# Two buffers for the split keys of a cross-attention, and its context load issued from ScalarE

## The chip, the cores and the metric

One core of a Trainium2 chip runs the whole program. The time is the device time of one execution in microseconds (us). Three executions of the kernel before gave 2511.39, 2504.19 and 2509.62 us, with a median of 2509.62 us. The profiled execution is a fourth one.

## The reference

A two-layer gated decoder over 32 batches of 56 queries with 128 channels. Each layer attends to a context of 1500 keys per batch and then runs a feed-forward part (in layer 0 a self-attention and a mixture of experts, in layer 1 a mixture of experts). The two cross-attentions are what matters here:

```python
q = query @ qw + qb; k = ctx @ kw + kb; v = ctx @ vw + vb        # 16 heads of 8 channels
att = softmax(where(mask, q @ k.T / sqrt(8), -inf))              # 56 x 1500 per head and batch
x = x + tanh(gate) * ((att @ v) @ ow + ob)
```

Layer 0 has a mask of 32 x 56 x 1500, layer 1 has none. All is float32.

## The kernel before

The program is a row of phases with a barrier between them. `xattn_phase` (L251) runs twice: as the masked phase (roughly 70 to 1010 us of the span) and as the unmasked one (roughly 1390 to 2260 us). Each goes through 32 batches, one after the other; batch b lives in slot s = b % 2 of every double-buffered tile. The engines run their own programs and meet through semaphores. `over_batches` (L367) writes the first and the last pair of batches out and puts the others in a loop; TensorE (PE) has all 32 written out.

**Keys.** A key must enter the bf16 matmuls with about the accuracy of float32. So the keys of a batch (C = 128 channels x 1500, in three thirds u of 500) are projected by PE in float32 into the PSUM bank `m0_ps` (`keys`, L511), and then split into three bf16 parts in the tile `kpart`:

- ScalarE (ACT) writes part 0, `take_keys` (L724, L731);
- VectorE (DVE) writes bank minus part 0 into `krest`, `rest_of_keys` (L848, L853), and so frees the bank for the next third;
- GpSimd (POOL) writes parts 1 and 2 out of `krest`, `split_keys` (L460, L465 and L467);
- SyncE (SP) then copies the parts by DMA from `kpart` into `kpack`, where six of every eight partitions carry one part each: `pack_keys` (L404, L406), six DMAs of 187.5 KB for each half of the heads.

`kpart` has one buffer, `kpack` two. ACT may therefore overwrite `kpart` only when both halves of the batch before have been copied: `take_keys(b + 1, 0)` waits for both `kpack_dma[s]` semaphores (L727 to L730).

**A batch** has eight steps t, one for each pair of heads. PE (L612) does, in every step, three row scores (`row_scores`, L547, whose maxima DVE takes), the key scores of an earlier pair (`key_scores`, L559) and the weighted values of a still earlier one (`weigh`, L583). Between them stand, in a fixed order: the three thirds of the keys of batch b + 1 in steps 0, 1 and 2 (third u waits for the `krest` of third u - 1, L624 and L627), the values of batch b in steps 1, 3 and 4, and in step 4 `turn_maxima` and in step 5 `place_queries`. ACT (L763) takes, in step 0, the first third of the keys, then the exponentials of an earlier pair (`exps`, L715), then the maxima (`take_maxima`, L743). In step 4 it takes the last third of the values (L769), the exponentials, and the maxima of the first half.

**SP's queue** (L424) has in batch b, in this order: wait until POOL has split the keys of b + 1; pack half 0; wait until the values of batch b are done (PE, step 4); load the context of batch b + 2, 750 KB, into the slot just read (`load_context`, L394, L395); wait until the key scores of batch b - 1 are done (also step 4); pack half 1; and in the masked phase load two masks, one after a wait for the end of the batch. PE waits for the context in step 0 of the next batch (L619) and for the two halves of `kpack` in steps 0 and 4 of it (L553).

```python
sp.wait_ge(k2_ready, SB * (b + 2)); pack_keys(1 - s, 0)            # L430
sp.wait_ge(v_done, SB * (b + 1));   load_context(b + 2, s)         # L433
sp.wait_ge(t_done, 2 * PAIRS * b);  pack_keys(1 - s, 1)            # L437
```

Of the kernel before, what the change touches and what calls it, by code (L numbers as in the profile page):

```python
# [17 lines left out]
BF16 = mybir.dt.bfloat16  # L18
ALU = mybir.AluOpType
ACT = mybir.ActivationFunctionType  # L20
AX = mybir.AxisListType

C = 128
T = 56
KEYS = 1500
# [7 lines left out]
SB = 3  # L33
SW = KEYS // SB
# [7 lines left out]
SLOTS = len(Q_PART)  # L42
# [208 lines left out]
def xattn_phase(nc, res, w, now, mask, ph):  # L251
# [14 lines left out]
    with ExitStack() as ctx:  # L266
# [5 lines left out]
        wq, wk, wv, wo = (now["t"][name] for name in ("wq", "wk", "wv", "wo"))  # L272
        bias = now["t"]["bias"]
        ctxT = now["t"]["ctxT"]
        kpart = sb("kpart", [C, 3, KEYS], BF16)
        krest = sb("krest", [C, SB, SW])
        kpack = sb("kpack", [C, 2, PAIRS, KEYS], BF16)
        qpack = sb("qpack", [C, 2, PAIRS, 2, QW], BF16)
# [112 lines left out]

        @block.sync
        def _(sp):
            def load_context(b, s):  # L394
                sp.dma_start(ctxT[:, s, :], w["ctxT"][bass.ds(b, 1), :, :].rearrange("a c k -> (a c) k")).then_inc(ctx_dma[s], 16)  # L395

            def load_mask(b, s):
                for half in range(2):
                    sp.dma_start(maskb[half * QW:half * QW + T, s, :], mask[bass.ds(b, 1), :, :].rearrange("a q k -> (a q) k")).then_inc(mask_dma[s], 16)

            def load_maskT(b):
                sp.dma_start(maskT[:, :, :], w["maskT"][bass.ds(b, 1), :, :, :].rearrange("a k j q -> (a k) j q")).then_inc(maskT_dma, 16)

            def pack_keys(s, half):  # L404
                for x in PACK_ORDER:
                    sp.dma_start(kpack[x:C:8, s, half * HALF:(half + 1) * HALF, :],  # L406
                                 kpart[half * C // 2:(half + 1) * C // 2, K_PART[x - 2], :]).then_inc(kpack_dma[s][half], 16)

            if masked:
                load_maskT(0)  # L410
            sp.wait_ge(set_up, SETUPS)
            for x in range(2):
                for s in range(2):
                    sp.dma_start(kpack[x:C:8, s, :, :], ones[:, :]).then_inc(ones_dma, 16)
            if masked:
                load_mask(0, 0)
                load_mask(1, 1)
                sp.wait_ge(pen0_ready, 1)
                load_maskT(1)
            sp.wait_ge(k2_ready, SB)  # L420
            pack_keys(0, 0)
            pack_keys(0, 1)

            def batch(i, s, first, last):  # L424
                b = 2 * i + s
                final_pair = isinstance(i, int) and i == B // 2 - 1
                if not last:


                    sp.wait_ge(k2_ready, SB * (b + 2))  # L430
                    pack_keys(1 - s, 0)
                if not final_pair:
                    sp.wait_ge(v_done, SB * (b + 1))  # L433
                    load_context(b + 2, s)
                if not last:
                    if not first:
                        sp.wait_ge(t_done, 2 * PAIRS * b)  # L437
                    pack_keys(1 - s, 1)
                if not final_pair:
                    if masked:  # L440
                        sp.wait_ge(pen0_ready, b + 2)
                        load_maskT(b + 2)
                        sp.wait_ge(s_taken, THIRDS * (b + 1))
                        load_mask(b + 2, s)

            over_batches(sp, batch)

        @block.gpsimd
        def _(pool):
            pool.memset(ones[:, :], 1.0).then_inc(set_up, 1)  # L450
            pool.memset(zero[:, :], 0.0).then_inc(set_up, 1)
            pool.memset(qpack[:, :, :, :, :], 0.0).then_inc(set_up, 1)
            if masked:
                pool.memset(maskb[:, :, :].bitcast(F32), 0.0).then_inc(set_up, 1)
            pool.memset(vx[:, :, :, :, 2 * DH:32], 0.0).then_inc(set_up, 1)
            pool.wait_ge(set_up, SETUPS - 1)
            pool.memset(vx[:, :, :, :, 2 * DH:2 * DH + 1], 1.0).then_inc(set_up, 1)
            pool.wait_ge(set_up, SETUPS)

            def split_keys(b):  # L460

                for u in range(SB):
                    cols = slice(u * SW, (u + 1) * SW)
                    pool.wait_ge(krest_ready, SB * b + u + 1)
                    pool.tensor_tensor(kpart[:, 1, cols], krest[:, u, :], zero[:, 0:1].to_broadcast([C, SW]), ALU.add).then_inc(k1_ready, 1)  # L465
                    pool.wait_ge(k1_ready, SB * b + u + 1)
                    pool.tensor_tensor(kpart[:, 2, cols], krest[:, u, :], kpart[:, 1, cols], ALU.subtract).then_inc(k2_ready, 1)  # L467

            def make_mask(i, s, early_one):
                if not early_one:  # L470
                    pool.wait_ge(mask_ready, 2 * i + s)
                pool.wait_ge(mask_dma[s], 32 * (i + 1))
                pool.tensor_tensor(pool_carrier[:, 0:1], zero[:, :], zero[:, :], ALU.add)
                pool.tensor_scalar(maskb[:, s, :].bitcast(F32), maskb[:, s, :], 0.0, MASKED, ALU.is_equal, ALU.mult).then_inc(mask_ready, 1)  # L474

            def make_pen0(b):
                if not (isinstance(b, int) and b == 0):
                    pool.wait_ge(pen_ready, b)
                pool.wait_ge(maskT_dma, 16 * (b + 1))
                pool.tensor_tensor(pool_carrier[:, 1:2], zero[:, :], zero[:, :], ALU.add)  # L480
                pool.tensor_scalar(pen0[:, :, :], maskT[:, :, :], 0.0, MASKED, ALU.is_equal, ALU.mult).then_inc(pen0_ready, 1)

            def make_pen(b, s, free):
                pool.wait_ge(live_ready, b + 1)
                if free is not None:
                    pool.wait_ge(t_done, free)
                pool.tensor_tensor(pen[:, s, :, :], pen0[:, :, :], live[:, :].unsqueeze(1).to_broadcast([C, KCH, T]), ALU.mult).then_inc(pen_ready, 1)

            def batch(i, s, first, last):
                b = 2 * i + s  # L490
                if not last:
                    split_keys(b + 1)
                    if masked:
                        pool.wait_ge(mpart_ready, 2 * b + 1)
                        make_pen(b + 1, 1 - s, None if first else 2 * PAIRS * b)
                        make_mask(i + s, 1 - s, False)
                        if not (isinstance(i, int) and i == B // 2 - 1):
                            make_pen0(b + 2)

            if masked:  # L500
                make_pen0(0)
            split_keys(0)
            if masked:
                make_mask(0, 0, True)
                make_pen(0, 0, None)
                make_pen0(1)
            over_batches(pool, batch)
# [206 lines left out]
        def _(act):  # L714
# [6 lines left out]
                act.wait_ge(t_done, 2 * n + 2)  # L721
                act.activation(pT[:, t % 2, 2 * TB * ROWS:], sT_ps[:, 2, 0:TB * ROWS], ACT.Exp).then_inc(p_ready, 1)  # L722

            def take_keys(b, u, before):  # L724

                act.wait_ge(k_done, SB * b + u + 1)
                if u == 0 and before is not None:  # L727
                    s, count = before
                    for half in range(2):
                        act.wait_ge(kpack_dma[s][half], count)  # L730
                act.activation(kpart[:, 0, u * SW:(u + 1) * SW], m0_ps[:, 0:SW], ACT.Identity, bias=bias[:, 1:2]).then_inc(k0_ready, 1)  # L731

            def take_values(b, s, u):
                act.wait_ge(v_done, SB * b + u + 1)
# [28 lines left out]
            def batch(i, s, first, last):  # L763
                b = 2 * i + s
                for t in range(PAIRS):
                    if t < SB and not last:
                        take_keys(b + 1, t, (s, 16 * SLOTS * (i + 1)))
                    if t == 3 or t == 4:
                        take_values(b, s, t - 2)  # L769
                    if t == 5 and not last:  # L770
# [7 lines left out]
                    if t == 1:  # L778
                        if not first:
                            take_pv(b - 1, 0)  # L780
                        take_values(b, s, 0)
                    if t == 4:
                        take_maxima(b, s, 0)
                    if t == 5 and not first:
                        take_pv(b - 1, 1)
# [8 lines left out]
                act.wait_ge(q32_ready, n + 1)  # L794
                act.activation(qpart[:, 0, cols], q32[:, cols], ACT.Copy).then_inc(q0_ready, 1)
            for u in range(SB):
                take_keys(0, u, None)
            for n in range(N):
                cols = slice(n * W, (n + 1) * W)
                act.wait_ge(qrest_ready, n + 1)  # L800
# [16 lines left out]
        def _(dve):  # L817
# [27 lines left out]
                dve.wait_ge(mcast_ready, n)  # L845
                dve.tensor_tensor(mpart[:, cols, 1], nmax[:, :], mpart[:, cols, 0], ALU.subtract).then_inc(mpart_ready, 1)

            def rest_of_keys(b, u):  # L848

                dve.wait_ge(k0_ready, SB * b + u + 1)  # L850
                if not (isinstance(b, int) and b == 0):
                    dve.wait_ge(k2_ready, SB * (b - 1) + u + 1)
                dve.scalar_tensor_tensor(krest[:, u, :], m0_ps[:, 0:SW], bias[:, 1:2], kpart[:, 0, u * SW:(u + 1) * SW], ALU.add, ALU.subtract).then_inc(krest_ready, 1)  # L853

            def find_live(b):

# [18 lines left out]
            def batch(i, s, first, last):  # L875
                b = 2 * i + s
                for t in range(PAIRS):
                    for k in range(SB):
# [1 line left out]
                        if k == 0 and t % HALF == 0 and not (first and t == 0):  # L880
                            split_maxima(b - 1 if t == 0 else b, 1 if t == 0 else 0)
                        if k == 1 and t < SB and not last:
                            rest_of_keys(b + 1, t)
                        if k == 1 and t == 6 and not first:
                            normalise(b - 1)
                        if k == 0 and t == 7 and not first:
# [12 lines left out]
                dve.wait_ge(q0_ready, n + 1)  # L899
                dve.tensor_tensor(q32[:, cols], q32[:, cols], qpart[:, 0, cols], ALU.subtract).then_inc(qrest_ready, 1)  # L900
            for u in range(SB):
                rest_of_keys(0, u)
            for n in range(N):
                cols = slice(n * W, (n + 1) * W)
                dve.wait_ge(qrest_ready, n + 1)
# [883 lines left out]
```

## Time and profile before

| | |
|---|---|
| median of three executions | 2509.62 us |
| the profiled execution's own time | 2509.46 us |
| its span, first to last instruction | 2507.7 us |
| mean granted TensorE clock | 0.952 |
| PE busy | 2267.9 us, 90% |
| DVE busy | 1529.9 us, 61% |
| ACT busy | 1351.8 us, 54% |
| POOL busy | 819.9 us, 33% |

The span covers all phases; the two cross-attentions fill some 1800 us of it. Busy is a share of the span, and a matmul's end is modelled. PEld is the loading of weights, which runs beside PE. In the tables of waits a row says which instruction waited, what ended its wait, how long in total, how often, and the longest.

### The profile page before, as it was taken

The page shows a single profiled execution, that of the slowest core. Times are in us where ns is not written, and L with a number is a line of the kernel's source. Part 1 is how long each engine was busy: PE and PEld are TensorE (multiplying, and loading weights), DVE is VectorE, ACT ScalarE, POOL GpSimd, SP SyncE. Part 2 cuts the span into 40 slices and gives each one's busy share as a digit, 9 for nine tenths or more (in the row PEclk, how much of TensorE's full clock was granted, in tenths as well). Part 3 has the DMA queues.
Part 4 walks back from the last instruction along what each step waited for, and adds up shares of the span by engine and source line. Part 5 has one row for each costly group of instructions (what it writes and reads, how often), then busy time and mean ns, then how long its engine had stood idle before and what let it go on. Part 6 is the DMA issues. An engine that isn't in the chain of part 4 may idle for free. (4 is left out here: it accounts for less than half of the span.)

```text
span 2507.7 us, 77402 instructions
## 1 busy us (share of the span) xinstructions
PE 2267.9 (90%) x30996; PEld 1570.3 (63%) x30996; DVE 1529.9 (61%) x4479; ACT 1351.8 (54%) x2346; POOL 819.9 (33%) x686
## 2 busy tenths in 40 slices
PE   4899999999999999799696898898889898897998
PEld 2576677767767777588543666666666666664554
DVE  3676666667766666377445666666667666673222
ACT  1466666666666666323222666666666666664443
POOL 4455555555555553055103222222222222210000
PEclk7999999999999999799686999999999999998999
DMA  5555555656555554100003454444544444431000
GB/s 154 129 143 136 133 132 140 145 145 147 143 140 132 133 138 98 31 1 0 17 1 91 118 120 110 100 106 111 124 108 100 112 121 114 102 88 68 1 0 15
DMA packets 86930, 247.46 MB, mean 99 GB/s; under 512 B 17488, under 2 KB 19344, under 8 KB 86288
## 3 DMA queue, kind: packets, MB, share of 16 engines
q1 hardware_dynamic: 86672, 243.43, 39.7%
q8 instruction: 234, 3.83, 0.7%
q14 instruction: 24, 0.20, 0.0%
HBM read 91.92 MB, written 0.92 MB: 37 GB/s over the span
## 5 line engine op out<-in xcount | busy, mean ns | idle before, releaser
L828 DVE CUSTOM_DVE_ANT_0 p_scratch<-p_row_ps,p_maskb 128x500 f32<-128x500 f32 x768 | 503.1, 674 | 253.3 <-issue 244.4
L830 DVE TENSOR_REDUCE p_mxp<-p_row_ps 128x1 f32<-128x500 f32 x768 | 495.7, 674 | 203.6 <-PE p_row_ps L556 202.8
L579 PEld LDWEIGHTS p_sT_ps<-p_qpack,p_kpack 128*128 128x128 bf16 (+1 forms) x6144 | 444.1, 101 | 219.5 <-issue 59.1
L556 PE MATMUL p_row_ps<-p_kpack,p_qpack 128*128 128x500 bf16 x1536 | 552.3, 384 | 30.5 <-DVE p_mxp L830 14.4
L579 PE MATMUL p_sT_ps<-p_qpack,p_kpack 128*128 128x112 bf16 (+1 forms) x6144 | 554.5, 215 | 5.0 <-ACT p_qpack L748 2.1
L720 ACT ACTIVATE p_pT<-p_sT_ps 128x896 f32<-128x896 f32 x512 | 468.4, 915 | 59.1 <-PE p_sT_ps L579 52.4
L465 POOL TENSOR_TENSOR p_kpart<-p_krest,p_zero 128x500 bf16<-128x500 f32 x192 | 196.6, 1024 | 723.8 <-DVE p_krest L853 723.5
L595 PE MATMUL p_pv_ps<-p_pT,p_vx 128*32 128x112 f32 (+1 forms) x12288 | 409.2, 265 | 4.8 <-issue 3.9
L595 PEld LDWEIGHTS p_pv_ps<-p_pT,p_vx 128*32 128x32 f32 (+1 forms) x12288 | 289.1, 111 | 47.6 <-issue 6.9
L512 PE MATMUL p_m_ps<-x_ctxT,x_wk 128*128 128x500 f32 x384 | 211.4, 634 | 98.1 <-DVE p_krest L853 84.7
L575 PE MATMUL p_sT_ps<-p_pen,identb 128*128 128x448 bf16 (+2 forms) x1024 | 285.2, 307 | 3.2 <-ACT p_qpack L748 1.9
L731 ACT ACTIVATE p_kpart<-p_m_ps,x_bias 128x500 bf16<-128x500 f32 x192 | 130.0, 677 | 278.4 <-DMA p_kpack<-p_kpart 215.1
L722 ACT ACTIVATE p_pT<-p_sT_ps 128x448 f32<-128x448 f32 x512 | 278.6, 544 | 0.2 <-PE p_sT_ps L579 0.2
L556 PEld LDWEIGHTS p_row_ps<-p_kpack,p_qpack 128*128 128x128 bf16 x1536 | 135.9, 100 | 149.7 <-issue 67.9
L735 ACT ACTIVATE p_vx<-p_m_ps 128x512 f32<-128x512 f32 x192 | 114.6, 597 | 209.4 <-PE p_m_ps L518 209.4
L467 POOL TENSOR_TENSOR p_kpart<-p_krest,p_kpart 128x500 bf16<-128x500 f32 x192 | 218.7, 1139 | 15.1
L518 PEld LDWEIGHTS p_m_ps<-x_wv,x_ctxT 128*128 128x128 f32 (+1 forms) x1536 | 204.0, 192 | 15.8 <-issue 0.5
L853 DVE SCALAR_TENSOR_TENSOR p_krest<-p_m_ps,x_bias,p_kpart 128x500 f32<-128x500 f32 x192 | 140.9, 734 | 106.4 <-ACT p_kpart L731 106.0
L518 PE MATMUL p_m_ps<-x_wv,x_ctxT 128*128 128x128 f32 (+1 forms) x1536 | 204.9, 277 | 0.0
L474 POOL TENSOR_SCALAR p_maskb<-p_maskb 128x1500 f32<-128x1500 int32 x32 | 168.2, 5257 | 0.0
L512 PEld LDWEIGHTS p_m_ps<-x_ctxT,x_wk 128*128 128x128 f32 x384 | 68.2, 195 | 128.8 <-DVE p_krest L853 104.0
L1262 ACT ACTIVATE p_hs<-p_h_ps,e_b 128x448 f32<-128x448 f32 x128 | 80.9, 633 | 105.0 <-PE p_h_ps L1229 94.0
(208 smaller groups left out, 2518.6 us busy)
## 6 DMA issues: line engine op xcount, KB each, us to landing
p_kpack<-p_kpart SPq DMA_DIRECT2D x768, 187.5 KB, 4.7
x_ctxT<-in_ctxT SPq DMA_DIRECT2D x60, 750.0 KB, 8.5
p_maskb<-in_mask SPq DMA_DIRECT2D x64, 328.1 KB
p_maskT<-in_maskT SPq DMA_DIRECT2D x32, 336.0 KB, 8.1
e_w<-in_w SPq DMA_DIRECT2D x2, 2048.0 KB, 11.1
x_ctxT<-in_ctxT SPq DMA_DIRECT2D x2, 1500.0 KB, 6.1
p_kpack<-p_ones SPq DMA_DIRECT2D x8, 375.0 KB, 5.9
p_qsel<-in_qsel SPq DMA_DIRECT2D x1, 1536.0 KB, 6.6
```

The source lines that it names most:

```text
L465: pool.tensor_tensor(kpart[:, 1, cols], krest[:, u, :], zero[:, 0:1].to_broadcast([C, SW]), ALU.add).then_inc(k1_ready, 1)
L467: pool.tensor_tensor(kpart[:, 2, cols], krest[:, u, :], kpart[:, 1, cols], ALU.subtract).then_inc(k2_ready, 1)
L512: pe.matmul(m0_ps[:, 0:SW], wk[:, :], ctxT[:, s, u * SW:(u + 1) * SW], start=True, stop=True).then_inc(k_done, 1)
L518: mm = pe.matmul(m1_ps[0:m, jj * C:(jj + 1) * C], ctxT[:, s, j * KC:j * KC + m], wv[:, :], start=True, stop=True)
L556: pe.matmul(row_ps[:, (SB * t + k) % 2, 0:SW], qpack[:, s, t, :, :].rearrange("x h q -> x (h q)"), kpack[:, s, t, k * SW:(k + 1) * SW], st ...
L575: pe.matmul(sT_ps[0:m, k, c0:c0 + len(group) * ROWS].rearrange("x (j h q) -> x j h q", h=2, q=T), res["identb"][:, 0:m], pen[:, s, j0:j0 + ...
L579: mm = pe.matmul(sT_ps[0:m, k, c:c + ROWS].rearrange("x (h q) -> x h q", q=T), kpack[:, s, t, j * KC:j * KC + m], qpack[:, s, t, :, 0:T], ...
L595: mm = pe.matmul(pv_ps[32 * g:32 * g + 32, (t % HALF) * ROWS:(t % HALF + 1) * ROWS], vx[0:m, s, j, t, :], pT[0:m, t % 2, j * ROWS:(j + 1) ...
L720: act.activation(pT[:, t % 2, 0:2 * TB * ROWS].rearrange("p (k w) -> p k w", k=2), sT_ps[:, 0:2, 0:TB * ROWS], ACT.Exp).then_inc(p_ready, 1)
L722: act.activation(pT[:, t % 2, 2 * TB * ROWS:], sT_ps[:, 2, 0:TB * ROWS], ACT.Exp).then_inc(p_ready, 1)
L828: dve.tensor_tensor_reduce(scratch[:, turn, :], bank, maskb[:, s, k * SW:(k + 1) * SW].bitcast(F32), 1.0, -3.0e38, ALU.add, ALU.max, mxp[: ...
L830: dve.tensor_reduce(mxp[:, t, k:k + 1], bank, AX.X, ALU.max).then_inc(s_taken, 1)
```

## The change

`kpart` gets a second buffer, by the slot of the batch, so that `take_keys(b + 1)` waits for the packing of batch b - 1 instead of that of batch b. The load of the context leaves SP's queue and stands in ACT's, in step 4 after the exponentials and before `take_maxima`. There it waits for the same values; ACT has waited for them already when it takes their last third in the same step. SP's order is then: pack half 0, wait for the key scores, pack half 1, masks.

```diff
-        kpart = sb("kpart", [C, 3, KEYS], BF16)
+        kpart = sb("kpart", [C, 2, 3, KEYS], BF16)
@@ SP
-                if not final_pair:
-                    sp.wait_ge(v_done, SB * (b + 1))
-                    load_context(b + 2, s)
-                if not last:
                     if not first:
                         sp.wait_ge(t_done, 2 * PAIRS * b)
                     pack_keys(1 - s, 1)
@@ ACT
-            def take_keys(b, u, before):
+            def take_keys(b, s, u, packed):
                 act.wait_ge(k_done, SB * b + u + 1)
-                if u == 0 and before is not None:
-                    s, count = before
+                if u == 0 and packed is not None:
                     for half in range(2):
-                        act.wait_ge(kpack_dma[s][half], count)
+                        act.wait_ge(kpack_dma[s][half], packed)
+            def load_context(b, s):
+                act.wait_ge(v_done, SB * (b - 1))
+                act.dma_start(ctxT[:, s, :], w["ctxT"][bass.ds(b, 1), :, :].rearrange("a c k -> (a c) k")).then_inc(ctx_dma[s], 16)
@@ ACT, batch
-                        take_keys(b + 1, t, (s, 16 * SLOTS * (i + 1)))
+                        take_keys(b + 1, 1 - s, t, None if first else 16 * SLOTS * (i + s))
...
                     if t == 4:
+                        if not (isinstance(i, int) and i == B // 2 - 1):
+                            load_context(b + 2, s)
                         take_maxima(b, s, 0)
```

The other edits of the diff add the slot index to `kpart` in `pack_keys`, `split_keys`, `take_keys` and `rest_of_keys`.

## Rows read from the trace of the kernel before

**Rows 1.** The page, part 1: busy time, share of the span, instructions.
```profile
PE 2267.9 (90%) x30996; PEld 1570.3 (63%) x30996; DVE 1529.9 (61%) x4479; ACT 1351.8 (54%) x2346; POOL 819.9 (33%) x686
```

**Rows 2.** Busy time by stretch, masked and unmasked; last: PEclk, DMA share, GB/s.
```profile
80.00:1020.00 940.00, 917.76 (x14539) 655.72 (x14531) 639.16 (x2759) 586.85 (x1010) 481.84 (x333) 1.00 0.56 135
1400.00:2240.00 840.00, 758.10 (x12419) 538.42 (x12421) 573.09 (x1073) 535.60 (x953) 191.22 (x178) 0.98 0.45 111
```

**Rows 3.** Waits of the unmasked phase: us in total, times, longest.
```profile
ACT p_kpart L731 <- DMA p_kpack<-p_kpart: 123.0, 30, 6.3
PEld p_m_ps L512 <- DVE p_krest L853: 66.6, 30, 3.4
PE p_m_ps L512 <- DVE p_krest L853: 57.9, 30, 3.2
PE p_m_ps L512 <- DMA x_ctxT<-in_ctxT: 11.6, 19, 2.1
```

**Rows 4.** Waits of the masked phase.
```profile
ACT p_kpart L731 <- DMA p_kpack<-p_kpart: 71.8, 30, 7.4
...
PE p_m_ps L512 <- DVE p_krest L853: 13.9, 19, 2.9
```

**Rows 5.** Timeline, unmasked, steps 0 and 1: start us, us, instruction, idle before.
```profile
1702.57 1.11 PE L512 MATMUL p_m_ps<-x_ctxT,x_wk 128*128 128x500 f32 x2 [0.15 <-DMA x_ctxT<-in_ctxT]
...
1704.32 0.68 DVE L830 TENSOR_REDUCE p_mxp<-p_row_ps 128x1 f32<-128x500 f32 x1 [0.49 <-PE p_row_ps L556]
...
1705.64 0.38 PE L556 MATMUL p_row_ps<-p_kpack,p_qpack 128*128 128x500 bf16 x1
1706.41 0.68 ACT L731 ACTIVATE p_kpart<-p_m_ps,x_bias 128x500 bf16<-128x500 f32 x1 [3.77 <-DMA p_kpack<-p_kpart]
...
1707.22 0.74 DVE L853 SCALAR_TENSOR_TENSOR p_krest<-p_m_ps,x_bias,p_kpart 128x500 f32<-128x500 f32 x1 [2.22 <-ACT p_kpart L731]
...
1708.01 2.03 PE L512 MATMUL p_m_ps<-x_ctxT,x_wk 128*128 128x500 f32 x2 [1.99 <-DVE p_krest L853]
```

**Rows 6.** Busy time by stretch, just behind that stall; eighth: PEclk.
```profile
1708.00:1711.40 3.40, 3.39 (x19) 1.90 (x23) 1.28 (x3) 2.13 (x5) 2.15 (x2) 0.54 0.02 5
```

**Rows 7.** The context load, whole span: issue in ns min/median/max, us to landing.
```profile
L395 SPq DMA_DIRECT2D x_ctxT<-in_ctxT x60: 362/706/1629, 82.1 to 2204.6; - x60
...
DMA to landing us min/median/max: 5.5/8.5/9.5
```

**Rows 8.** Timeline, unmasked, step 4: ACT and PE.
```profile
1721.58 0.55 ACT L722 ACTIVATE p_pT<-p_sT_ps 128x448 f32<-128x448 f32 x1
...
1722.33 0.72 ACT L748 ACTIVATE p_qpack<-p_m_ps 2x224 bf16<-2x224 f32 x2 [0.19 <-PE p_m_ps L544]
...
1723.10 0.57 PE L579 MATMUL p_sT_ps<-p_qpack,p_kpack 128*128 128x112 bf16 x8
```

**Rows 9.** Timeline, masked, step 4: ACT and PE.
```profile
528.91 0.54 ACT L722 ACTIVATE p_pT<-p_sT_ps 128x448 f32<-128x448 f32 x1
...
529.93 0.72 ACT L748 ACTIVATE p_qpack<-p_m_ps 2x224 bf16<-2x224 f32 x2 [0.48 <-PE p_m_ps L544]
...
530.71 0.36 PE L575 MATMUL p_sT_ps<-p_pen,identb 128*128 128x448 bf16 x1
```

**Rows 10.** Timeline of SP in the same unmasked batch.
```profile
1718.70 5.23 SPq L406 DMA_DIRECT2D p_kpack<-p_kpart  x6
1724.20 0.51 SPq L395 DMA_DIRECT2D x_ctxT<-in_ctxT  x1
```

**Rows 11.** Timeline, unmasked, start of the next batch.
```profile
1730.91 0.37 PE L556 MATMUL p_row_ps<-p_kpack,p_qpack 128*128 128x500 bf16 x1
...
1732.11 1.11 PE L512 MATMUL p_m_ps<-x_ctxT,x_wk 128*128 128x500 f32 x2 [0.82 <-DMA x_ctxT<-in_ctxT]
```

**Rows 12.** Busy time by stretch; the last two: share of the DMA engines, GB/s.
```profile
1727.00:1731.00 4.00, 3.61 (x84) 2.63 (x75) 3.13 (x7) 2.19 (x4) 0.00 (x0) 1.00 0.94 249
```

**Rows 13.** The pack DMAs of the unmasked phase (L406): us from issue to landing.
```profile
DMA to landing us min/median/max: 2.8/4.7/9.2
```

More of the change, by code:

```diff
@@ L393, in _ @@
         def _(sp):
-            def load_context(b, s):
-                sp.dma_start(ctxT[:, s, :], w["ctxT"][bass.ds(b, 1), :, :].rearrange("a c k -> (a c) k")).then_inc(ctx_dma[s], 16)
             def load_mask(b, s):
@@ L406, in pack_keys @@
                     sp.dma_start(kpack[x:C:8, s, half * HALF:(half + 1) * HALF, :],
-                                 kpart[half * C // 2:(half + 1) * C // 2, K_PART[x - 2], :]).then_inc(kpack_dma[s][half], 16)
+                                 kpart[half * C // 2:(half + 1) * C // 2, s, K_PART[x - 2], :]).then_inc(kpack_dma[s][half], 16)
             if masked:
@@ L438, in batch @@
                     pack_keys(1 - s, 1)
[L439 to L444, printed above, removed]
+                if masked and not final_pair:
+                    sp.wait_ge(pen0_ready, b + 2)
+                    load_maskT(b + 2)
+                    sp.wait_ge(s_taken, THIRDS * (b + 1))
+                    load_mask(b + 2, s)
             over_batches(sp, batch)
@@ L458, in _, with split_keys @@
             pool.wait_ge(set_up, SETUPS)
-            def split_keys(b):
+            def split_keys(b, s):
                 for u in range(SB):
@@ L464, in split_keys @@
                     pool.wait_ge(krest_ready, SB * b + u + 1)
-                    pool.tensor_tensor(kpart[:, 1, cols], krest[:, u, :], zero[:, 0:1].to_broadcast([C, SW]), ALU.add).then_inc(k1_ready, 1)
+                    pool.tensor_tensor(kpart[:, s, 1, cols], krest[:, u, :], zero[:, 0:1].to_broadcast([C, SW]), ALU.add).then_inc(k1_ready, 1)
                     pool.wait_ge(k1_ready, SB * b + u + 1)
-                    pool.tensor_tensor(kpart[:, 2, cols], krest[:, u, :], kpart[:, 1, cols], ALU.subtract).then_inc(k2_ready, 1)
+                    pool.tensor_tensor(kpart[:, s, 2, cols], krest[:, u, :], kpart[:, s, 1, cols], ALU.subtract).then_inc(k2_ready, 1)
             def make_mask(i, s, early_one):
@@ L491, in batch @@
                 if not last:
-                    split_keys(b + 1)
+                    split_keys(b + 1, 1 - s)
                     if masked:
@@ L501, in _ @@
                 make_pen0(0)
-            split_keys(0)
+            split_keys(0, 0)
             if masked:
@@ L722, in exps @@
                 act.activation(pT[:, t % 2, 2 * TB * ROWS:], sT_ps[:, 2, 0:TB * ROWS], ACT.Exp).then_inc(p_ready, 1)
-            def take_keys(b, u, before):
+            def take_keys(b, s, u, packed):
                 act.wait_ge(k_done, SB * b + u + 1)
-                if u == 0 and before is not None:
-                    s, count = before
+                if u == 0 and packed is not None:
                     for half in range(2):
-                        act.wait_ge(kpack_dma[s][half], count)
-                act.activation(kpart[:, 0, u * SW:(u + 1) * SW], m0_ps[:, 0:SW], ACT.Identity, bias=bias[:, 1:2]).then_inc(k0_ready, 1)
+                        act.wait_ge(kpack_dma[s][half], packed)
+                act.activation(kpart[:, s, 0, u * SW:(u + 1) * SW], m0_ps[:, 0:SW], ACT.Identity, bias=bias[:, 1:2]).then_inc(k0_ready, 1)
+            def load_context(b, s):
+                act.wait_ge(v_done, SB * (b - 1))
+                act.dma_start(ctxT[:, s, :], w["ctxT"][bass.ds(b, 1), :, :].rearrange("a c k -> (a c) k")).then_inc(ctx_dma[s], 16)
             def take_values(b, s, u):
@@ L796, in _ @@
             for u in range(SB):
-                take_keys(0, u, None)
+                take_keys(0, 0, u, None)
             for n in range(N):
@@ L846, in split_maxima, with rest_of_keys @@
                 dve.tensor_tensor(mpart[:, cols, 1], nmax[:, :], mpart[:, cols, 0], ALU.subtract).then_inc(mpart_ready, 1)
-            def rest_of_keys(b, u):
+            def rest_of_keys(b, s, u):
                 dve.wait_ge(k0_ready, SB * b + u + 1)
@@ L852, in rest_of_keys @@
                     dve.wait_ge(k2_ready, SB * (b - 1) + u + 1)
-                dve.scalar_tensor_tensor(krest[:, u, :], m0_ps[:, 0:SW], bias[:, 1:2], kpart[:, 0, u * SW:(u + 1) * SW], ALU.add, ALU.subtract).then_inc(krest_ready, 1)
+                dve.scalar_tensor_tensor(krest[:, u, :], m0_ps[:, 0:SW], bias[:, 1:2], kpart[:, s, 0, u * SW:(u + 1) * SW], ALU.add, ALU.subtract).then_inc(krest_ready, 1)
             def find_live(b):
@@ L882, in batch @@
                         if k == 1 and t < SB and not last:
-                            rest_of_keys(b + 1, t)
+                            rest_of_keys(b + 1, 1 - s, t)
                         if k == 1 and t == 6 and not first:
@@ L901, in _ @@
             for u in range(SB):
-                rest_of_keys(0, u)
+                rest_of_keys(0, 0, u)
             for n in range(N):
```

## The prediction, written before the changed kernel ran

> **What bounds the kernel now.** I read the page's busy times first, then busy time by stretch, then the waits of each phase, and last the timeline of one batch. PE is busy 90% of the span, DVE 61%, ACT 54% [rows 1], so PE is the engine whose idle time counts. By stretch the two cross-attentions differ [rows 2]: in the masked one PE is busy 917.8 of 940 us, in the unmasked one 758.1 of 840 us, with a mean granted clock of 0.98 instead of 1.00. So 22 us of PE's time are idle in the first and 82 us in the second, and that is about all that this change can win beside the clock.
>
> The waits say where the 82 us are [rows 3]. PE waits 57.9 us, once in each of 30 batches, for `krest` ahead of the second third of the keys, and ACT's L731, from which `krest` is made, waits 123.0 us for the pack DMAs. It is one chain: pack DMA, ACT part 0, DVE rest, PE. The timeline of one batch shows it [rows 5]: PE ends its row score at 1706.02 and could start the keys, but ACT got to part 0 only at 1706.41 (3.77 us idle, until the last pack landed), DVE's rest ran from 1707.22 to 1707.96, and PE went on at 1708.01, 1.99 us late. In the masked phase the chain exists too, with 71.8 us of wait in ACT, but PE's share of it is 13.9 us in 19 batches [rows 4]: its steps are longer, and the wait mostly fits in them. A further 11.6 us of the unmasked phase are PE waiting for the context itself, 19 times [rows 3].
>
> **The change part by part.**
>
> *Second buffer of `kpart`.* ACT's part 0 no longer waits for the pack of the current batch but for one a whole batch older, which is over. What is late next? In the batch of [rows 5] PE's first third of the keys ends at 1703.68; ACT writes part 0 until about 1704.4. DVE comes to `krest` behind its score L830, which ends at 1705.00, and needs 0.74 us, so `krest` is there at 1705.74. PE wants it at 1706.02 [rows 5]. That is 0.28 us of slack: DVE's place in its own queue is the next limit, and it just fits. So I count the whole PE wait on `krest` as gone: 57.9 us unmasked [rows 3] and 13.9 us masked [rows 4]. The bounds: PEld's wait for the same thing is 66.6 us [rows 3], so at most some 9 us more; if the slack of 0.28 us were missed by as much again in each of 30 batches, 8 us less. I take PE's own numbers, since the 1.99 us of the timeline is what PE lost there. ACT's other work behind L731 (exponentials, maxima) moves forward with it and can't become late by this.
>
> *The clock behind the stall.* Just behind the stall PE was granted 0.54 over 3.4 us [rows 6], that is almost all of it at the lower level, 1.2 GHz, and the keys took 2.03 us there [rows 5]. PE had been idle 1.99 us before the clock fell. A mean of 0.98 over 840 us [rows 2] is 4% of the time at half clock, 34 us, in which a bound PE loses half: 17 us. The masked phase, with shorter stalls, stays at 1.00. I expect the falls to go with the stalls and take 17 us; bounds 0 (they have another cause) and 25 us (the mean is rounded, 0.97 would be 50 us at half clock).
>
> *The context load out of SP's queue.* SP has six packs (5.23 us of issuing), the context (0.51 us) and six packs again [rows 10]. The context was issued at 1724.20 because the packs of half 0 stand ahead of it, and PE waited 0.82 us for it at 1732.11 [rows 11]. On ACT it comes behind L722, which ends at 1722.13 [rows 8]: 2.1 us sooner. PE's waits for it were 2.1 us at most, 11.6 us in total [rows 3]; I take all 11.6 as gone. The bounds: 11.6 gained; or, if sharing the DMA engines with the packs makes it land later by as much as it starts sooner, nothing. Half 1 of the packs starts some 0.6 us sooner and is not wanted before step 4 of the next batch, so it is worth nothing. The longer cover of the masks' loads in the masked phase is no term either: SP's queue gets shorter by one issue in each batch and nothing is added to it.
>
> *The issue on ACT.* ACT has issued no DMA so far. On SP the same load takes 362 to 1629 ns, median 706 [rows 7]; I take 0.70 us, and a semaphore wait that is already met. It stands ahead of `take_maxima`, for which PE's key scores of step 5 wait, and behind it are ACT's copies of the queries and the next exponentials. Unmasked [rows 8]: ACT is free at 1722.13 and L748 starts at 1722.33, which covers 0.20 us; L748 ends at 1723.05 and PE starts at 1723.10, another 0.05. So PE gets 0.70 - 0.25 = 0.45 us later, times 30 batches, 13.5 us. Masked [rows 9]: free at 529.45, L748 at 529.93 to 530.65, PE at 530.71, so 0.48 + 0.06 are covered and 0.16 us are left, times 30, 4.8 us. Together 18.3 us. At 362 ns it is 0.11 x 30 = 3 us; at 1629 ns it is 1.38 x 30 + 1.09 x 30 = 74 us.
>
> *Sum.* 57.9 + 13.9 + 17 + 11.6 - 18.3 = 82.1 us. The profiled execution took 2509.46 us around a span of 2507.7, and the median is 2509.62, so I take it from the median: 2509.6 - 82.1 = 2427.5, say 2428 us.
>
> The Trainium skill, "DMA: Bandwidth & Descriptors", section "Issuing engines are not separate DMA queues", says that DMAs from any engine end up on the same 16 DMA engines and interleave, and that issuing from several saves only the sequencer's time. The trace agrees that the engines are full at this place: a share of 0.94 at 249 GB/s [rows 12]. By that rule the second queue gives the context no bandwidth of its own, and what it gains the packs of half 0 lose. That is the first rival; the sum is not changed by it.
>
> **The rivals.**
>
> *Half 0 late.* The context enters at 1722.1 instead of behind all of half 0, so up to its whole 0.77 MB goes ahead of half 0's last packets: 0.77 MB at 249 GB/s [rows 12] is 3.1 us. The last of half 0 is issued at about 1723.2 (1718.70 + 5/6 of 5.23 + issue) and with the median landing of 4.7 us [rows 13] is there at 1727.9; plus 3.1 is 1731.0. PE wants it at 1730.91 [rows 11]. On the median that is 0.1 us, but single landings go up to 9.2 us, and if the packs land 1 us late in each unmasked batch, this costs 30 us: 2458 us. For it: the DMA engines are full there. Against: the packs move on their share in the meantime. In the masked phase the context is issued at 529.4, after the packs of half 0, and some 9 us are left. Chance 0.13.
>
> *Dear issue on ACT.* SP's own issues of this load spread from 362 to 1629 ns [rows 7]. If ACT's load behaves like the slowest of its kind, 1.63 us, the cost is 74 us and the gain 26: 2483 us. Between this and the forecast lies 2455. Chance 0.12.
>
> *Slower than before: ACT held while SP issues its six packs.* ACT's load comes at 1722.1, in the middle of SP's half 0, which is issued until 1723.9 [rows 10], with half 1 right behind it. If the two queues' issues are served one burst after the other, ACT stands still for about one burst of 5.2 us [rows 10], with the maxima, the queries and the exponentials behind it, and PE with them: (5.2 - 0.25) x 30 + (5.2 - 0.54) x 30 = 288 us against 100 gained: 2698 us. It decides the sign from an issue of 2.1 us on (100 us over 60 batches, 1.67 us, plus the mean cover of 0.4). Against: the slowest context issue in 60 is 1.63 us, though SP's queue was full there too [rows 7]. Chance 0.05.
>
> *No gain: the wait moves.* If something else held PE in step 1 (DVE's scores, or the maxima of L748), the 72 us of `krest` waits would come back under another name and the issue on ACT would eat the rest: about 2500 us. The timeline gives no candidate; PE's weights were free to load at 1706. Chance 0.05.
>
> *More gained.* With PEld's wait instead of PE's, with all of the clock's 25 us and an issue of 362 ns: 66.6 + 13.9 + 25 + 11.6 - 3 = 114, 2396 us. Chance 0.12.
>
> **How the numbers follow.** The forecast, 2428 us with 2410 to 2448 as its own range, has 0.53. Its neighbours reach from 2396 to 2483. Leaving out the best gains and the two rivals at the end, the range is 2402 to 2470. A change of 0.3% (7.5 us) is about what a measurement can tell. Faster: the forecast, half 0 late, the dear issue and more gained, 0.90. Within 0.3%: part of "the wait moves", 0.04. Slower: the held ACT and the rest, 0.06.
>
> **What would show it.** Right: ACT's L731 shows no wait for the pack DMA; PE's wait at L512 for `krest` falls from 57.9 and 13.9 us to a few; the stretch from 1400 on has a clock near 1.00; PE's busy share there rises from 90% to about 97%; a new wait of PE for L748 of about 0.45 us in each unmasked batch; an issue row for the context on ACT with a median near 0.7 us. Wrong: PE's L556 waiting for pack DMAs in step 0 (half 0 late); L748 several us behind L722 (issue on ACT dear or held); PE waiting at L512 for the context more often than 19 times; low clock though the stalls are gone.

## The result, and the profile after

The changed kernel took 2394.3 us (median of 4, 2389.4 to 2402.1) against 2510.5 us of the kernel before on the same chip: ratio 0.954, 95% interval 0.9505 to 0.9575. It is 116 us faster where 82 were forecast, and 8 us below the low end of the range (2402 to 2470). The sign and the main mechanism were right; the size was not.

The page of the changed kernel, part 1, beside [rows 1]: PE's busy time fell too, by 41 us, and its idle time (span less busy) from 239.8 to 165.8 us, by 74.

```profile
span 2392.6 us, 77346 instructions
PE 2226.8 (93%) x30996; PEld 1563.2 (65%) x30996; DVE 1527.2 (64%) x4479; ACT 1362.7 (57%) x2346; POOL 820.6 (34%) x686
```

The waits over the whole span, first of the kernel before (its phases are in [rows 3, 4]), then of the changed one (the key projection L512 is L504 now, ACT's part 0 L731 is L722, the weighted values L595 are L587). ACT has no wait for the packs any more, and PE's wait for the context has no row. The wait for `krest` that is left stands at the starts of the phases. PE's wait for ACT's maxima (L748, now L744), which stand right behind the issue of the context, is what it was. What has grown is "issue", in which PE waited for nothing that the profile shows.

```profile
ACT p_kpart L731 <- DMA p_kpack<-p_kpart: 215.1, 62, 12.8
...
PE p_m_ps L512 <- DVE p_krest L853: 84.7, 55, 3.2
...
PE p_m_ps L512 <- DMA x_ctxT<-in_ctxT: 13.2, 20, 2.1
...
PE p_pv_ps L595 <- issue: 3.9, 4, 1.5
PE p_sT_ps L579 <- ACT p_qpack L748: 2.1, 3, 1.1
```

```profile
PE p_m_ps L504 <- DVE p_krest L851: 8.8, 5, 2.7
PE p_row_ps L548 <- issue: 8.2, 12, 1.7
PE p_pv_ps L587 <- issue: 7.5, 7, 1.8
PE p_sT_ps L571 <- issue: 2.6, 4, 0.8
PE p_sT_ps L571 <- ACT p_qpack L744: 2.1, 3, 1.1
```

Busy time by stretch, from the result of batch 1 to that of batch 30 of each phase (ACT's write to `UPD`): 29 batches in each row, with the same number of PE's instructions before and after. First the kernel before, then the changed one; a row is the stretch, its length, the busy time of PE, PEld, DVE, ACT and POOL, then PEclk, DMA share and GB/s.

```profile
154.70:1008.20 853.50, 839.95 (x13298) 600.39 (x13296) 590.88 (x2548) 535.93 (x923) 443.53 (x308) 1.00 0.56 135
1447.70:2261.60 813.90, 733.18 (x12034) 520.47 (x12032) 555.77 (x1042) 518.61 (x923) 180.91 (x168) 0.98 0.44 107
```

```profile
147.10:988.00 840.90, 834.22 (x13298) 602.83 (x13296) 591.29 (x2548) 543.16 (x923) 444.13 (x308) 1.00 0.56 137
1413.20:2146.40 733.20, 707.78 (x12034) 515.68 (x12032) 553.25 (x1042) 521.11 (x924) 181.02 (x168) 1.00 0.50 119
```

An unmasked batch went from 28.1 to 25.3 us, a masked one from 29.4 to 29.0. In the unmasked stretch PE lost 55.3 us of idle time and 25.4 us of busy time, and the granted clock is back at 1.00.

The timeline of ACT in step 4 of an unmasked batch, beside [rows 8] ("ACTq" is ACT's sequencer, which issues DMAs; ACT's other rows are its engine). The load starts at 1606.98, while the first exponential still runs and before the second one starts, although it stands behind the second in the program. L744 has the same 0.19 us of wait as before. ACT's own work does not notice the load.

```profile
1606.54 0.91 ACT L712 ACTIVATE p_pT<-p_sT_ps 128x896 f32<-128x896 f32 x1
1606.98 0.34 ACTq L727 DMA_DIRECT2D x_ctxT<-in_ctxT  x1
1607.33 0.55 ACT L714 ACTIVATE p_pT<-p_sT_ps 128x448 f32<-128x448 f32 x1
1608.08 0.72 ACT L744 ACTIVATE p_qpack<-p_m_ps 2x224 bf16<-2x224 f32 x2 [0.19 <-PE p_m_ps L536]
```

### The profile page after: what moved, and what is told of

It reads as the page before. It is cut to its first block and busy times, and to the rows that moved or that the text cites. A ratio compares the mean times of both kernels' runs of the same rounds, so it can differ in the third digit from the quotient of the medians.

```text
span 2392.6 us, 77346 instructions
## 1 busy us (share of the span) xinstructions
PE 2226.8 (93%) x30996; PEld 1563.2 (65%) x30996; DVE 1527.2 (64%) x4479; ACT 1362.7 (57%) x2346; POOL 820.6 (34%) x686
## 5 line engine op out<-in xcount | busy, mean ns | idle before, releaser
L571 PE MATMUL p_sT_ps<-p_qpack,p_kpack 128*128 128x112 bf16 (+1 forms) x6144 | 549.0, 213 | 7.9 <-issue 2.6
L587 PE MATMUL p_pv_ps<-p_pT,p_vx 128*32 128x112 f32 (+1 forms) x12288 | 405.9, 263 | 8.5 <-issue 7.5
L587 PEld LDWEIGHTS p_pv_ps<-p_pT,p_vx 128*32 128x32 f32 (+1 forms) x12288 | 285.9, 109 | 52.2 <-issue 9.8
L731 ACT ACTIVATE p_vx<-p_m_ps 128x512 f32<-128x512 f32 x192 | 114.9, 598 | 200.7 <-PE p_m_ps L510 200.7
L722 ACT ACTIVATE p_kpart<-p_m_ps,x_bias 128x500 bf16<-128x500 f32 x192 | 130.4, 679 | 148.1 <-PE p_m_ps L504 148.1
L504 PE MATMUL p_m_ps<-x_ctxT,x_wk 128*128 128x500 f32 x384 | 199.4, 601 | 8.9 <-DVE p_krest L851 8.8
L567 PEld LDWEIGHTS p_sT_ps<-p_pen,identb 128*128 128x128 bf16 (+1 forms) x1024 | 106.5, 104 | 39.7 <-ACT p_qpack L744 16.6
```

Of the source, the lines that this page charges most:

```text
L504: pe.matmul(m0_ps[:, 0:SW], wk[:, :], ctxT[:, s, u * SW:(u + 1) * SW], start=True, stop=True).then_inc(k_done, 1)
L567: pe.matmul(sT_ps[0:m, k, c0:c0 + len(group) * ROWS].rearrange("x (j h q) -> x j h q", h=2, q=T), res["identb"][:, 0:m], pen[:, s, j0:j0 + ...
L571: mm = pe.matmul(sT_ps[0:m, k, c:c + ROWS].rearrange("x (h q) -> x h q", q=T), kpack[:, s, t, j * KC:j * KC + m], qpack[:, s, t, :, 0:T], ...
L587: mm = pe.matmul(pv_ps[32 * g:32 * g + 32, (t % HALF) * ROWS:(t % HALF + 1) * ROWS], vx[0:m, s, j, t, :], pT[0:m, t % 2, j * ROWS:(j + 1) ...
```

## The experiments

Each kernel was timed in five rounds beside the kernel before on the same chip. That kernel had 2506.5 us beside the first four and 2499.9 us beside the last four, so ratios are compared, not times of different groups.

**The second buffer alone.** The changed kernel, with the context load taken off ACT and put back in SP's queue, between the halves of the packs:

```diff
+                if not final_pair:
+                    sp.wait_ge(v_done, SB * (b + 1))
+                    load_context(b + 2, s)
```

> The second buffer of kpart alone; the context load stays in SP's queue between the two halves of the packs. Theory A (the whole surplus is the chain pack, ACT, DVE, PE and the clock behind it): PE's wait for krest and the low clock go as with both edits, only PE's wait for the context (11.6 us, perhaps up to 25) stays: 2400 to 2420 us. Rival B (the context's move gives the 30 us that were not forecast, since packs and fetches of instructions find freer DMA engines): 2428 us or more.

Measured: 2395.6 us, ratio 0.955 (0.9521 to 0.9579), the same as with both edits. B falls. A holds in what it says of the waits, though the time is 4 us below its range, for a reason that comes with the account below. The buffer is the whole gain, as far as intervals of some 7 us to either side can tell, and moving the context is worth nothing beside it. The waits say why: 13.0 us of waits for the context stay, and the "issue" waits are 2.7 us instead of 18.3.

```profile
PE p_m_ps L511 <- DMA x_ctxT<-in_ctxT: 13.0, 18, 2.4
PE p_m_ps L511 <- DVE p_krest L851: 8.5, 4, 2.7
PE p_pv_ps L594 <- issue: 2.7, 5, 0.9
```

Its stretches of 29 batches (masked, unmasked), to be read against the pair of the kernel before above:

```profile
147.90:983.50 835.60, 833.12 (x13298) 602.32 (x13296) 590.75 (x2548) 541.88 (x924) 443.37 (x308) 1.00 0.57 138
1412.80:2146.70 733.90, 707.74 (x12034) 512.65 (x12033) 552.71 (x1042) 519.98 (x924) 180.97 (x168) 1.00 0.49 119
```

**The context on ACT alone.** `kpart` keeps one buffer:

```diff
-                    sp.wait_ge(v_done, SB * (b + 1))
-                    load_context(b + 2, s)
+                        load_context(b + 2, s)       # ACT, step 4, ahead of take_maxima
```

> The context load on ACT alone; kpart has one buffer, so ACT's part 0 still waits for the packs of the current batch. Theory A: half 1 of the packs lands at most about 1 us sooner, so of the 72 us of krest waits some 45 to 60 remain and the low clock in most batches; the 11.6 us of context waits go: 2465 to 2500 us. Rival B: 2475 us or less with the krest waits as before, that is a gain outside of both waits.

Measured: 2482.4 us, ratio 0.9894 (0.9865 to 0.9924). Within A's range and above B's. ACT's wait for the packs falls from 215.1 to 165.6 us over the span and PE's for `krest` from 84.7 to 69.4; the "issue" waits are there, as in the changed kernel. So the move has a gain when the packs are waited for, and the two edits don't add up: 24 us alone, nothing on top of the buffer. In the spans it is 22.7 us: the two waits of PE give 28.5, the "issue" waits take 14.8 back, and 35 stalls fewer, at the 0.27 us each that a later section works out, give some 9.5. The clock is 0.952 in both.

```profile
ACT p_kpart L725 <- DMA p_kpack<-p_kpart: 165.6, 55, 13.1
PE p_m_ps L506 <- DVE p_krest L854: 69.4, 40, 3.1
PE p_pv_ps L589 <- issue: 10.5, 8, 2.6
PE p_row_ps L550 <- issue: 5.9, 9, 1.4
PE p_sT_ps L573 <- issue: 2.3, 4, 1.1
```

**The idle stretch filled.** The kernel before, with matmuls that nobody needs in place of idling:

```diff
                     if t == 1 and not last:
+                        if not masked and not first:
+                            for _ in range(40):
+                                pe.matmul(pv_ps[:, 448:512], res["identb"][:, :], ones[:, 0:64], start=True, stop=True)
                         pe.wait_ge(krest_ready, SB * (b + 1) + 1)
```

> The kernel before with 40 matmuls of 64 columns, whose result nobody reads, ahead of PE's wait for the first krest in the unmasked phase: PE is busy for some 1.5 of the 1.9 us in which it stood idle, and ends its wait at the same moment. Theory C (the idle stretch brings the lower clock): the half clock of 44 us in that phase goes to under 10 us, and the kernel gains the clock's share alone, 15 to 25 us: 2485 to 2497 us. Rival D (the clock falls for another reason): half clock as before, 2508 to 2515 us.

Measured: 2493.6 us, ratio 0.994 (0.9916 to 0.9964), 9 to 21 us faster, by doing more work. Theory C holds: the clock is 1.00 in the unmasked phase instead of 0.97, so the idle stretch brings the lower level (1.2 instead of 2.4 GHz). The 29 batches between the first and the last context load, first in the kernel before, then with the filler:

```profile
1382.00:2204.60 822.60, 737.64 (x12005) 522.59 (x12005) 555.98 (x1040) 521.06 (x926) 187.37 (x174) 0.97 0.45 110
1383.70:2187.90 804.20, 751.64 (x13161) 544.58 (x13161) 554.76 (x1040) 518.83 (x925) 187.74 (x174) 1.00 0.47 113
```

They are 18.4 us shorter. The figure is good to a few us only: the masked stretch, in which nothing was changed, is 5 us longer in this trace than before, and PE's wait for the context grew from 11.6 to 17.2 us. The filler does not fill the whole wait, and the keys behind it still start after a gap and take 1.10 us, so what a restart costs is the same in both kernels and stands outside of the 18 us:

```profile
1701.43 1.10 PE L512 MATMUL p_m_ps<-x_ctxT,x_wk 128*128 128x500 f32 x2 [1.18 <-DVE p_krest L856]
```

**More issues on ACT: five, and one.** The changed kernel, with small loads right behind the context's. ACT also waits for those of the batch before, which have long landed:

```diff
+                for d in range(5):        # 1 in the second of these kernels
+                    act.dma_start(junk[:, d, :], w["ctxT"][0:1, 0:16, 0:128].rearrange("a c k -> (a c) k")).then_inc(junk_dma, 16)
```

> The changed kernel with five more DMAs of 8 KB each issued by ACT right behind the context load (they write a tile that nobody reads). Theory E (an issue takes ACT's sequencer 0.34 us, runs beside the exponential that is already executing, and costs nothing until it outlasts it): 5 x 0.34 = 1.7 us more, of which some 0.75 us is still covered; PE's wait for L744 grows by some 0.9 us in each unmasked and 0.6 us in each masked batch: 2430 to 2450 us. Rival F (ACT's issues never hold ACT up): 2390 to 2400 us. Rival G (each issue stands in line with ACT's work, as was forecast): 5 x 0.34 x 60 = 102 us, 2490 us or more.

> The changed kernel with one DMA of 8 KB more (read by nobody) issued by ACT right behind the context load. With five of them each took 0.84 us and ACT stood still for them. Theory L (an issue that meets a busy queue takes about 0.84 us and holds ACT up only beyond the 0.75 us that the exponential covers): 0.1 to 0.5 us late in each batch, 2400 to 2425 us. Rival M (the cost began with the number of issues, the second one is as cheap as the first): 2392 to 2400 us.

Measured with five: 2709.0 us, ratio 1.0793 (1.0764 to 1.0823). That is 315 us above the changed kernel, far beyond E and three times the 102 us of G. Its timeline of ACT shows the five taking 4.22 us together, after the context's 0.38, and ACT idle for 3.95 us ahead of L750. So ACT stands still for all that L716 doesn't cover, as E has it; what E had wrong is the length of an issue, 0.34 us each where these are 0.84:

```profile
1601.61 0.38 ACTq L729 DMA_DIRECT2D x_ctxT<-in_ctxT  x1
1601.96 0.55 ACT L716 ACTIVATE p_pT<-p_sT_ps 128x448 f32<-128x448 f32 x1
1602.11 4.22 ACTq L733 DMA_DIRECT2D p_junk<-in_ctxT  x5
1606.46 0.72 ACT L750 ACTIVATE p_qpack<-p_m_ps 2x224 bf16<-2x224 f32 x2 [3.95 <-issue]
```

The issues over the whole span (ns, min/median/max) and PE's waits for L750, 240 us together. The mean clock is 0.908 instead of 0.962:

```profile
L733 ACTq DMA_DIRECT2D p_junk<-in_ctxT x300: 367/878/1866, 75.9 to 2404.6; - x150
PE p_sT_ps L573 <- ACT p_qpack L750: 121.5, 33, 4.7
PE p_sT_ps L569 <- ACT p_qpack L750: 118.8, 33, 4.7
```

Measured with one: 2395.1 us, ratio 0.9584 (0.9564 to 0.9603), against 0.9551 (0.9531 to 0.957) of the changed kernel in the same group: some 8 us more, with intervals that touch, so the time alone doesn't tell L from M, though it lies in M's range and below L's. The trace does: PE waits 13.7 us for L750, 9.7 more than in the changed kernel, and in the timeline the second issue runs until 1608.40 and L750 starts 0.12 us after that, 0.75 us behind L716 instead of 0.19. The row names PE's L538 as what ended the wait, but that was done at 1607.92. That is L's mechanism, at the low end of its price; the "issue" waits are 10.6 us fewer in this trace and hide it in the time.

```profile
1607.22 0.55 ACT L716 ACTIVATE p_pT<-p_sT_ps 128x448 f32<-128x448 f32 x1
1607.36 1.04 ACTq L733 DMA_DIRECT2D p_junk<-in_ctxT  x1
1608.52 0.72 ACT L750 ACTIVATE p_qpack<-p_m_ps 2x224 bf16<-2x224 f32 x2 [0.75 <-PE p_m_ps L538]
```

The context's issue has a median of 360 ns here, the one behind it 581 ns, and five behind it 878 ns: the first issue behind a pause is short, later ones take 1.6 to 2.4 times as long.

**The changed kernel once more.**

> The changed kernel once more, unaltered, so that the others of this group stand beside it on one chip: 2388 to 2402 us.

Measured: 2386.9 us, one below what was expected of it, on a chip on which the kernel before was faster as well (2499.9); the ratio, 0.9551, is that of the first time.

**The context in thirds, from SP and from ACT.** Each third is loaded when its values are done, two of them while the DMA engines stand all but idle (their share was 0.02 in [rows 6]):

```diff
@@ SP
+            def load_context(b, s, u):
+                sp.wait_ge(v_done, SB * (b - 2) + u + 1)
+                cols = slice(u * VJ * KC, min(KEYS, (u + 1) * VJ * KC))
+                sp.dma_start(ctxT[:, s, cols], ...).then_inc(ctx_dma[s], 16)
@@ SP, batch: ahead of the packs of half 0 (third 2 between the halves)
+                    load_context(b + 2, s, 0)
+                    load_context(b + 2, s, 1)
@@ PE: waits for three loads
-                            pe.wait_ge(ctx_dma[1 - s], 16 * (i + s))
+                            pe.wait_ge(ctx_dma[1 - s], 48 * (i + s))
```

From ACT, each third stands in its queue behind ACT's own copy of the values of that third.

> The second buffer of kpart, and the context loaded in three parts from SP's queue, each as soon as the values of its third of the keys are done (steps 1, 3 and 4), so that two thirds of it move while the DMA engines are idle and one third between the packs. Theory H (what the context still costs the version with the second buffer alone is PE's 13 us of waits for it, because it stands behind six packs): these waits go, 2376 to 2390 us. Rival I (the waits come back at the packs or as waits for nothing shown): 2392 to 2400 us.

> The same thirds, issued from ACT behind the eviction of each third of the values. Theory J (the 16 us of PE's waits for nothing shown, which came with the context on ACT's queue, come from the collision of two full queues in step 4): with one third left in step 4 they shrink to under 8 us, 2378 to 2392 us, as with the thirds on SP. Rival K (they come with the second queue as such): they stay at 16 us or more, 2392 to 2402 us.

Measured: 2367.8 us from SP, ratio 0.9472 (0.9457 to 0.9486), and 2370.0 us from ACT, ratio 0.9484 (0.9467 to 0.9502). Both gain more than H and J expected and beat the changed kernel of the same group by 19 and 17 us. Neither has a wait of PE for the context, nor one "issue" wait of PE at the lines of the cross-attention. So J holds against K: it was not the second queue as such, but the whole context, issued from it beside the packs in step 4. The load of a third lands in 2.7 us in the median, that of the whole context in 7.8 (us, min/median/max; first from SP, then in the changed kernel):

```profile
DMA to landing us min/median/max: 2.4/2.7/6.2
```

```profile
DMA to landing us min/median/max: 5.7/7.8/10.2
```

In the stretches of the version with thirds from SP, cut as above, PE is busy for 99.8% and 98.1%, and an unmasked batch takes 24.6 us instead of 25.3:

```profile
145.10:979.80 834.70, 832.69 (x13298) 602.17 (x13296) 592.29 (x2548) 542.14 (x924) 445.25 (x307) 1.00 0.55 138
1408.10:2122.30 714.20, 700.62 (x12034) 512.86 (x12032) 552.36 (x1042) 520.19 (x924) 181.01 (x168) 1.00 0.49 122
```

## Why the prediction was right in its mechanism and wrong in its size

*The buffer, right.* The chain pack, ACT, DVE, PE is gone, and DVE's place in its queue, named as the next limit, held, with less room than was read: without a stall the keys start 0.22 us behind the start of the row score and not at its end, so PE wanted `krest` at 1705.86, and the slack was 0.12 us, not 0.28. PE's waits for `krest` fell by 75.9 us over the span (84.7 to 8.8); 71.8 were in the sum.

*The clock, right.* 17 us were in the sum, and the filled stall gave 18.4 in the unmasked stretch (13 in the median of whole executions, 9 to 21). The clock is at 1.00 where the stalls are gone. One reading was off: the clock fell before the stall ended, not behind it. PEclk is 0.95 from 1705 to 1708, which is 0.3 us at the lower level, after some 1.7 us of idle time.

```profile
1705.00:1708.00 3.00, 1.02 (x18) 0.33 (x10) 0.78 (x2) 1.59 (x3) 0.00 (x0) 0.95 0.03 8
```

*The context's wait, right, but given back.* PE's 13.2 us for the context went (11.6 in the sum). In their place PE's "issue" waits, 3.9 us at one line of the attention, became 18.3 at three of them, 14.4 more. The prediction had no such term. It came with the whole context on ACT's queue, also when the context alone was moved; it did not come with the buffer alone, and went when two thirds of the load left step 4. It was 7.7 us with one more issue behind the context's and none with five, where ACT held PE up in step 4 anyway.

The traces point to PE's own instructions arriving late. They are moved by DMA too (queue "q8 instruction" on the page: 234 packets of 16 KB in the whole span). In the two phases of the changed kernel (100 to 1010 and 1375 to 2200 us) 14 of the 22 "issue" waits of PE, 13.8 of their 17.6 us, end 2.4 to 3.0 us behind the start of such a packet. By chance it would be one in thirteen, since only 7.5% of the time lies so behind a packet. The same holds for 16 of 22 with the context alone, for all 4 before the change and for all 5 with the buffer alone. That is a coincidence in time and no experiment: no run moved the instructions.

*The issue on ACT, wrong.* 18.3 us were deducted; it cost nothing that shows: PE's waits for the maxima behind it are 4.0 us over the span (2.1 and 1.9, at two lines) before and after. The step put the issue in line behind the end of L722. It runs in the sequencer beside the exponential that is already executing, 0.34 us long, and is over before ACT wants its next instruction. The Trainium skill, "Perfetto Trace Analysis", section "Sequencer Loop", has an engine instruction pushed into a queue of its engine and a control instruction executed by the sequencer itself. The trace agrees, if an issue is of the second kind, with 1606.98 ahead of 1607.33.

The length was off too: 344 ns in the median against the 706 that I took from SP's rows, which stand behind six packs. It is not that ACT is the faster issuer: SP's own issues of the thirds, two in three of which stand ahead of the packs, have a median of 357 ns. The Trainium skill, the same page, section "DMA Instruction — HWDGE (DVE, Sync)", counts the wait for a shared descriptor generator into an issue's time. The 878 ns in the median for the five issues behind the context's would fit, though no run here tells that wait from another.

*PE's lost time beside a stall, missing from the sum, the other large part of the miss.* The prediction took PE's idle time as all that a stall costs. But PE's busy time fell by 41 us, some 18 of them clock. The masked stretch shows it without any clock, at 1.00 in both: the buffer alone made it 17.9 us shorter for the same 13298 instructions, of which 11.1 us were idle time (13.6 to 2.5) and 6.8 busy time. The timeline of the changed kernel says where that comes from:

```profile
1621.59 0.39 PE L548 MATMUL p_row_ps<-p_kpack,p_qpack 128*128 128x500 bf16 x1
...
1621.81 1.00 PE L504 MATMUL p_m_ps<-x_ctxT,x_wk 128*128 128x500 f32 x2
```

Without a stall the keys start 0.22 us behind the start of the row score, not 0.38 behind it at its end, as in [rows 5], and take 1.00 us instead of the 1.11 of a restart [rows 11]. Together that is 0.27 us for each stall beside its idle time. It is so in the whole trace: at the higher clock the keys took 1.10 to 1.11 us behind all 62 stalls of the kernel before, and 1.00 us in the median of the 178 times that they came without one in the changed kernel. With some 50 stalls behind `krest` and 20 behind the context gone that makes 19 us, an estimate from these rows. The masked stretch bears it out in part: 19 stalls there make 5.1 of the 6.8 us. With the context alone moved it closes the sum to 1 us. No run isolates the term.

*The account, in us of the profiled span (115.1 less):* `krest` 75.9, clock 18.4, context 13.2, "issue" waits -14.4, restarts about 19; together 112. The forecast had 71.8, 17, 11.6, 0, 0 and -18.3 for ACT. Two errors of one sign, 18 and 19 us, and one of the other, 14, make most of the 33 us; some 7 more are spread over the terms that held, and 3 are a rest. Each term comes from single traces and is good to a few us, so the small rest says less than it seems to. The "issue" waits also brought two falls of the clock back, 3.4 us each, behind waits of 1.6 and 1.7 us; what they cost stands in no term.

*The rivals.* "Half 0 late" did not happen: single packs land later (6.4 us in the median over the span instead of 4.7), but PE waits for them only at the starts of phases. "Dear issue" and "ACT held" did not happen with one issue. ACT held up by its issues is real with five more. The rule that DMAs from any engine interleave on the same 16 DMA engines (the Trainium skill, "DMA: Bandwidth & Descriptors", section "Issuing engines are not separate DMA queues") is borne out by the landings: from issue to landing the context's median fell from 8.5 to 7.8 us with the move and the packs' rose from 4.7 to 6.4. "The wait moves" happened for 14 us, at "issue". "More gained" was near in time, 2396 us; its short issue was right, its other extra terms (PEld's wait and 25 us of clock) are not what the runs show.

## What to carry to other kernels

When an engine early in a chain waits for DMAs that only free a buffer, price the wait at the bound engine, then add what the engine loses at each restart and the lower clock behind it; here these were some 37 us on top of 76, about half of them worked out and not isolated. A DMA issued beside an instruction that already runs on that engine was free here, but only the first one: the second was partly paid for, and a burst of five blocked the engine. If a load waits behind a burst of copies, look for the time at which parts of its buffer are already free and the DMA engines idle, before giving it another queue: that brought 17 to 19 us where the other queue brought nothing.

## What the runs showed of the hardware that was not expected

- An issue on ACT took 344 ns in the median (344 to 402 in 60) while SP's of the same load, behind six packs, took 706; five more behind it had 878 in the median and up to 1866. SP's issues of thirds had 357.
- Forty needless matmuls in each unmasked batch made the kernel 0.6% faster (0.4 to 0.8), by keeping the clock at 1.00.
- A stall of PE cost 0.27 us more than its gap shows: the matmuls behind it took 1.10 instead of 1.00 us and could not start beside the one before them.
- One large load, issued from a second queue beside a burst of copies, makes PE wait up to 1.8 us at a time (2.6 with the context alone moved) for nothing that the profile shows; in thirds, from either queue, it doesn't. Most of these waits end 2.4 to 3.0 us behind the start of a packet of instructions.
